# A Kronecker mixture of experts on one core: products in tiles of 32 rows, the bias on VectorE, and an inner tensor with its features innermost

## The edit

Up: each of the products by GA becomes four matmuls of 32 rows that read GA and an unmasked xd (now copied by ACT), and the product by GB becomes 32 matmuls of 32 rows that read GB in place, into two banks. DVE adds the two banks and the bias; the bias matmuls, ACT's copy of GB and DVE's mask are gone. PE's program of `kron_up` is unrolled. Gelu writes H with its 64 features innermost, so the second route's matmuls read it with a step of 64 elements. Down: PE reads H in place; the fold has 32 rows, comes one turn earlier, and py and pr have fewer buffers. The last quarter's recurrence is cut into two halves. Two DVE operations after the first gather and POOL's splitting of the bias are gone. `K["mn"]`, `K["foldn"]`, `K["half4"]`, `K["same"]` leave the table of constants.

```diff
@@ -769,15 +769,12 @@
     def scale_and_mask(dve):
         link = K["dve_chain"].on(dve)
         dve.wait_ge(s_pb, 64 * turn + 16 * cls)
-        link(nc.vector.tensor_scalar(pb[:, 0:NBK] if cls == 4 else prob[:], pb[:, 0:NBK], scale[:], None, ALU.mult))
-        if cls == 4:
-            for q in range(2):
-                link(nc.vector.tensor_scalar(prob[:, :, q], pb[:, 0:NBK], K["half4"][:, q:q + 1], None, ALU.mult))
+        link(nc.vector.tensor_scalar(prob[:], pb[:, 0:NBK], scale[:], None, ALU.mult))
...
@@ -844,14 +836,14 @@
 
     with Memory(nc, "up") as m:
         xm = space[:, 0, :].rearrange("p (j b o) -> p j b o", j=2, b=BPT)
-        xd = space[:, 1, :].rearrange("p (j b o) -> p j b o", j=2, b=BPT)
-        vd = space[:, 2:4, :].rearrange("p j (b k o) -> p j b k o", b=BPT, k=2)
-        gb = m.sb("gb", [P, 2, BPT, P])
+        xd = space[:, 1, 0:64 * BPT].rearrange("p (j b o) -> p j b o", j=2, b=BPT)
+        vd = space[:, 2, :].rearrange("p (j b k o) -> p j b k o", j=2, b=BPT, k=2)
+        sums = m.sb("sums", [P, 2, BANK])
         warm = m.sb("warm", [P, 1])
         px, pv = m.ps("px", [P, 2, BANK]), m.ps("pv", [P, 2, BANK])
-        ph = m.ps("ph", [P, 2, BANK])
-        s_fetch, s_xm, s_px, s_xd, s_pv, s_vd, s_ph, s_h, s_gb = (
-            m.sem(k) for k in ("fetch", "xm", "px", "xd", "pv", "vd", "ph", "h", "gb"))
+        ph = m.ps("ph", [P, 2, 2, BANK])
...
@@ -894,47 +886,47 @@
                     pe.wait_ge(s_xd, v + 1)
                     freed(pe, s_vd, v)
                     for b in range(BPT):
-                        last = nc.tensor.matmul(pv[:, i, b * P:(b + 1) * P], xd[:, i, b, :],
-                                                GA[:, bass.ds(v * W + 2 * b, 2), :].rearrange("p k o -> p (k o)"),
-                                                start=True, stop=True)
+                        for n in range(4):
+                            row = slice(32 * n, 32 * (n + 1))
+                            last = nc.tensor.matmul(pv[row, i, b * P:(b + 1) * P], xd[row, i, b, :],
+                                                    GA[row, v * W + 2 * b:v * W + 2 * b + 2, :].rearrange("p k o -> p (k o)"),
+                                                    start=True, stop=True)
                     last.then_inc(s_pv, 1)
                 v = s - 2
                 if live(v):
                     pe.wait_ge(s_vd, v + 1)
-                    pe.wait_ge(s_gb, v + 1)
-                    freed(pe, s_h, v)
-                    high, low = (piece.rearrange("p (o c) -> p o c", o=1) for piece in (bias[:, 0:E64], bias[0:E64, E64:P]))
-                    nc.tensor.matmul(ph[:, j, :], K["twice"][:], high.to_broadcast([P, 2 * BPT, E64]), start=True, stop=False)
-                    nc.tensor.matmul(ph[:, j, :], K["twice"][0:E64, :], low.to_broadcast([E64, 2 * BPT, E64]), start=False, stop=False)
+                    freed(pe, s_sum, v)
                     for b in range(BPT):
-                        for q in range(2):
-                            half = slice(E64 * q, E64 * (q + 1))
-                            for k in range(2):
-                                last = nc.tensor.matmul(ph[half, j, b * P:(b + 1) * P], gb[half, j, b, k * E64:(k + 1) * E64],
-                                                        vd[half, j, b, k, :], start=False, stop=(b, k) == (BPT - 1, 1))
+                        for k in range(2):
+                            for n in range(4):
+                                row, half = slice(32 * n, 32 * (n + 1)), slice(E64 * (n // 2), E64 * (n // 2 + 1))
+                                last = nc.tensor.matmul(ph[half, j, n % 2, b * E64:(b + 1) * E64], GB[row, v * W + 2 * b + k, :],
+                                                        vd[row, j, b, k, :], start=k == 0, stop=k == 1, skip_group_check=True)
                     last.then_inc(s_ph, 1)
-            turns.run(pe, step)
+
+            for s in range(Turns.COUNT + 2):
+                step(s, s % 2)
 
         @block.vector
         def _(dve):
             def step(s, j):
-                if live(s):
-                    dve.wait_ge(s_px, s + 1)
-                    freed(dve, s_pv, s)
-                    nc.vector.tensor_tensor(
-                        xd[:, j, :, :].rearrange("p b (n j) -> p b n j", n=4),
-                        px[:, j, 0:32 * BPT].rearrange("p (b o j) -> p b o j", b=BPT, o=1).to_broadcast([P, BPT, 4, 32]),
-                        K["mn"].rearrange("p (o n j) -> p o n j", o=1, n=4).to_broadcast([P, BPT, 4, 32]),
-                        ALU.mult).then_inc(s_xd, 1)
                 v, i = s - 1, (j + 1) % 2
                 if live(v):
                     dve.wait_ge(s_pv, v + 1)
                     freed(dve, s_ph, v)
                     nc.vector.tensor_tensor(
-                        vd[:, i, :, :, :].rearrange("p b k (m o) -> p (b k) m o", m=2),
-                        pv[:, i, :].rearrange("p (w m o) -> p w m o", w=W, m=1).to_broadcast([P, W, 2, E64]),
-                        prob[:, bass.ds(v * W, W), :].rearrange("p k (m o) -> p k m o", o=1).to_broadcast([P, W, 2, E64]),
+                        vd[:, i, :, :, :].rearrange("p b k o -> p (b k) o"),
+                        pv[:, i, :].rearrange("p (w o) -> p w o", w=W),
+                        prob[:, bass.ds(v * W, W)].rearrange("p (k o) -> p k o", o=1).to_broadcast([P, W, E64]),
                         ALU.mult).then_inc(s_vd, 1)
+                v = s - 2
+                if live(v):
+                    dve.wait_ge(s_ph, v + 1)
+                    freed(dve, s_h, v)
+                    nc.vector.tensor_tensor(
+                        sums[:, j, :].rearrange("p (b m o) -> p m b o", m=2, o=E64),
+                        ph[:, j, :, 0:E64 * BPT].rearrange("p m (b o) -> p m b o", o=E64),
+                        bias[:].rearrange("p (m b o) -> p m b o", m=1, b=1).to_broadcast([P, 2, BPT, E64]), ALU.add).then_inc(s_sum, 1)
...
@@ -942,16 +934,15 @@
             nc.scalar.activation(warm[:], K["ident"][:, 0:1], ACT.Gelu)
 
             def step(s, j):
-                v, i = s - 1, (j + 1) % 2
-                if live(v):
-                    freed(act, s_ph, v)
-                    nc.scalar.copy(gb[:, i, :, :].rearrange("p b c -> p (b c)"),
-                                   GB[:, bass.ds(v * W, W), :].rearrange("p c o -> p (c o)")).then_inc(s_gb, 1)
+                if live(s):
+                    act.wait_ge(s_px, s + 1)
+                    freed(act, s_pv, s)
+                    nc.scalar.copy(xd[:, j, :, :].rearrange("p b o -> p (b o)"), px[:, j, 0:32 * BPT]).then_inc(s_xd, 1)
                 v = s - 2
                 if live(v):
-                    act.wait_ge(s_ph, v + 1)
-                    nc.scalar.activation(H[:, :, bass.ds(v * W, W)].rearrange("p o w -> p w o"),
-                                         ph[:, j, :].rearrange("p (w o) -> p w o", w=W), ACT.Gelu).then_inc(s_h, 1)
+                    act.wait_ge(s_sum, v + 1)
+                    nc.scalar.activation(H[:, bass.ds(v * W, W), :],
+                                         sums[:, j, :].rearrange("p (w o) -> p w o", w=W), ACT.Gelu).then_inc(s_h, 1)
...
@@ -964,32 +955,36 @@
     TURNS = Turns.COUNT
     W = 4 * BPT
     with Memory(nc, "down") as m:
-        hs = m.sb("hs", [P, 2, 2 * BPT, E64])
         vs = m.sb("vs", [P, 2, 4 * BPT, 32])
         pys = m.sb("pys", [P, 2, 32 * BPT])
-        pv, py, pr = m.ps("pv", [P, 2, BANK]), m.ps("py", [P, 2, BANK]), m.ps("pr", [P, 2, BANK])
-        pre = m.ps("pre", [P, 2, BANK])
+        pv, py, pr = m.ps("pv", [P, 2, BANK]), m.ps("py", [P, BANK]), m.ps("pr", [P, 4, BANK])
+        pre = m.ps("pre", [P, BANK])
...
+        tiles = [(k * C, C) for k in range(NT - 1)] + [((NT - 1) * C + k * C // 2, C // 2) for k in range(2)]
+        tile_of = lambda a, k: a[:, tiles[k][0]:sum(tiles[k]), :]
         flat = lambda a, k: tile_of(a, k).rearrange("p n t -> p (n t)")
         back = lambda a: a[:, ::-1]
-
-        def ready(s, lag):
-
-            k, rest = divmod(s - lag - TB, TB)
-            return k if rest == 3 and 0 <= k < NT else None
-
-        END = TURNS + 3
+        bank = lambda k, g: pre[:] if k < NT - 1 else (pv[:, 0, :], pv[:, 1, :], pre[:])[(3 * k + g) % 3]
...
+            return [k for k in range(len(tiles)) if s - lag == (TB * k + TB + 2 if k < NT - 1 else TURNS + 1)]
...
+        END = TURNS + 2
...
-                if s < TURNS:
-                    if s >= 2:
-                        pool.wait_ge(s_pv, s - 1)
-                    at = first_row(s) * 2 * BPT
-                    nc.gpsimd.tensor_tensor(
-                        hs[:, s % 2, :, :], H[:, :, at:at + 2 * BPT].rearrange("p o w -> p w o"),
-                        K["zero"][:].rearrange("p (w o) -> p w o", w=1).to_broadcast([P, 2 * BPT, E64]), ALU.add).then_inc(s_hs, 1)
...
             def fold(v):
                 pe.wait_ge(s_pys, v + 1)
-                if v >= 2:
-                    pe.wait_ge(s_y, v - 1)
```

(104 more changed lines are left out.)

65 lines of the change are left out of this document (26 added, 39 removed).

## The program it belongs to

```python
def kmoe(x_flat, W_router, A, B, scale, bias, d_in1, d_in2, d_out1, d_out2, top_k):
    logits = x_flat @ W_router.T
    vals, idx = jax.lax.top_k(logits, top_k)
    probs = jax.nn.softmax(vals, axis=-1)
    xs = x_flat.reshape(-1, d_in1, d_in2)
    Ag = A[idx]
    Bg = B[idx]
    Y = jnp.einsum('nkoi,nij,nkpj->nkop', Ag, xs, Bg)
    out = jnp.einsum('nkop,nk->nop', Y, probs).reshape(-1, d_out1 * d_out2)
    return out * scale + bias
...
h = kmoe(x_flat, W_up, A_up, B_up, scale_up, bias_up, D1, D2, F1, F2, TOP_K)        # 32,32 -> 64,64
h = jax.nn.gelu(h, approximate=False)
y = kmoe(h, W_down, A_down, B_down, scale_down, bias_down, F1, F2, D1, D2, TOP_K)   # 64,64 -> 32,32
...
x = x + _L1_ffn_ref(_L1_cond_ref(x, ...), ...)
x = x + _L2_ffn_ref(_L2_cond_ref(x, ...), ...)
```

## Where the time went without the edit

| what | before |
|---|---|
| time, median of 3 runs | 819.53 us |
| the profiled execution's own time | 819.31 us |
| its span in the trace | 817.2 us |
| TensorE matmul (PE) busy | 707.7 us (87%) |
| TensorE weight load (PEld) busy | 523.0 us (64%) |
| VectorE (DVE) busy | 452.1 us (55%) |
| ScalarE (ACT) busy | 365.7 us (45%) |
| GpSimd (POOL) busy | 273.0 us (33%) |
| first matmul of `kron_up` to its last | 360.25 to 426.4 us of the span |
| first matmul of the second route | 427.77 us |
| first matmul of `down_scan`'s products | 468.07 us |
| start of the next stage's first matmul | 555.28 us |

### Its profile

One profiled execution on the slowest core, in us unless ns is written; L12 is line 12 of the kernel. 1 busy time (PEld: TensorE's weight loads), 2 busy tenths in 40 slices (PEclk: granted clock), 3 DMA queues, 4 the chain that ended last, 5 costly groups with the idle time before them and its releaser, 6 DMA issues. The chain is left out here.

```text
span 817.2 us, 19347 instructions
## 1 busy us (share of the span) xinstructions
PE 707.7 (87%) x7937; PEld 523.0 (64%) x7937; DVE 452.1 (55%) x939; ACT 365.7 (45%) x683; POOL 273.0 (33%) x396
## 2 busy tenths in 40 slices
PE   4999799999999973569997789989689958999988
PEld 2566477777777743558877777736268746656544
DVE  3566768878976734554432735873023324465664
ACT  2667677876877711533330703561024311223232
POOL 5889609686940000033320143422720060000000
PEclk9999999999999975879998999978879978799999
DMA  6450062131000001020000020007321020403225
GB/s 215 110 159 1 1 188 73 53 103 53 1 0 1 1 1 32 8 106 2 0 1 2 18 78 4 4 1 280 116 61 39 26 55 8 104 26 79 81 57 122
DMA packets 28687, 46.42 MB, mean 57 GB/s; under 512 B 4321, under 2 KB 15585, under 8 KB 27969
## 3 DMA queue, kind: packets, MB, share of 16 engines
q1 hardware_dynamic: 27584, 43.22, 18.6%
q0 software_dynamic: 1024, 2.10, 0.9%
HBM read 40.06 MB, written 5.25 MB: 55 GB/s over the span
## 5 line engine op out<-in xcount | busy, mean ns | idle before, releaser
L544 DVE TENSOR_TENSOR front_hlo<-front_a,front_hhi 128x512 fp32r<-128x512 f32 x144 | 113.5, 790 | 52.7 <-ACT front_hhi L451 50.8
L444 ACT ACTIVATE front_a<-front_up,front_b 128x512 f32<-128x512 f32 x144 | 99.0, 688 | 34.3 <-PE front_up L296 24.8
L451 ACT CAST front_hhi<-front_a 128x512 fp32r<-128x512 f32 x144 | 88.0, 611 | 0.0
L294 PE MATMUL front_y<-front_hhi,front_whi 128*128 128x512 f32 x144 | 59.5, 413 | 8.0 <-DVE front_hlo L544 8.0
L294 PE MATMUL front_up<-front_thi,front_whi 128*128 128x512 f32 x144 | 63.5, 441 | 2.1 <-DVE front_tlo L499 2.1
L295 PE MATMUL front_up<-front_tlo,front_whi 128*128 128x512 f32 x144 | 58.2, 404 | 0.0
L296 PE MATMUL front_up<-front_thi,front_wlo 128*128 128x512 f32 x144 | 58.1, 403 | 0.0
L296 PE MATMUL front_y<-front_hhi,front_wlo 128*128 128x512 f32 x144 | 57.4, 399 | 0.0
L295 PE MATMUL front_y<-front_hlo,front_whi 128*128 128x512 f32 x144 | 57.3, 398 | 0.0
L1011 POOL TENSOR_TENSOR down_hs<-kron_H,zero 128x512 f32<-128x512 f32 x16 | 21.1, 1324 | 77.8 <-POOLq L62 52.4
L1687 PE MATMUL back_y<-back_hb,sorted_ew 128*128 128x512 f32 x80 | 41.6, 605 | 2.3 <-DVE back_hb L1870 2.3
(11 more groups left out here) (325 smaller groups left out, 1634.7 us busy)
## 6 DMA issues: line engine op xcount, KB each, us to landing
front_gate<-gate_rows SPq DMA_DIRECT2D x8, 1024.0 KB, 15.0
back_gate<-gate_rows SPq DMA_DIRECT2D x8, 1024.0 KB, 11.9
front_raw<-in_e_w SPq DMA_DIRECT2D x9, 512.0 KB, 4.4
sorted_w<-in_e_wp SPq DMA_DIRECT2D x8, 544.0 KB, 8.0
front_raw<-in_k_tab SPq DMA_DIRECT2D x4, 1024.0 KB, 4.8
kdn_wdown<-in_k_wdown SPq DMA_DIRECT2D x1, 2048.0 KB, 8.5
by_slot<-down_blank SPq DMA_DIRECT2D x1, 1472.0 KB, 7.6
from_slot<-sorted_yT SPq DMA_DIRECT2D x5, 256.0 KB, 2.3
```

The source lines that it names most:

```text
L294: nc.tensor.matmul(out, left[0], right[0], start=start, stop=False)
L444: nc.scalar.activation(a[:, u % 3, :], up[:, u % 3, :], ACT.Gelu_apprx_tanh, bias=b1[:, u % UNITS:u % UNITS + 1]).then_inc(s_act, 1)
L451: nc.scalar.copy(hhi[:, u % 3, :], a[:, u % 3, :]).then_inc(s_hi, 1)
L544: tt(hlo[:, u % 3, :], a[:, u % 3, :], hhi[:, u % 3, :].bitcast(F32), ALU.subtract).then_inc(s_lo, 1)
```

## A guess before measuring

PE was taken to bound the kernel where the change acts, by work in the up stage and by instruction arrival where unrolled. Terms -7 - 5 - 5 - 1.5 + 1.5 = -17 us gave 802.5 us, range 788 to 814.

## On the chip

Change in run time: +1.4%.

The changed kernel takes 831.92 us (median of four runs, 826.63 to 835.04) against 820.56 us for the kernel before, measured beside it: a ratio of 1.0141, 95% interval 1.0108 to 1.0174. It is slower by 11 us, outside the predicted range of 788 to 814 us and on the other side.

The account below looks back on a forecast made before the run.

Parts of the forecast that it names:

- against that I put 1.5 us for the second route: Second route: its 14.19 us of products, reading H with a step of 256 bytes, were to lose 1.5 us.
- the strongest way to a slower kernel: Stepped reads double the route's 14.19 us, up turns take 4.0 us or worse, clock falls: about 826 us; slower held 0.08.
- the 10 us of the down stage and the tail: Down stage: 4 us from fold and projections, 1 us from POOL's copy; tail: 5 us from overlapping halves and earlier fold.
- the arrival of instructions: Up stage, unrolled: PE's 256 instructions arrive in 3.73 us, which sets the turn, though its work wants some 2.3 us.
- where 3.7 had been put: Up stage: sixteen turns falling from 3.96 to 3.73 us each were to save 3.7 us.
- The head and the last turns: Up stage, its beginning and end: an estimated saving of 3 us.
- where 7 had been put: Whole up stage: 3.7 us from its turns and 3 us from head and last turns, taken as 7 us saved.
- the cheaper fold: Down stage: same record count, cheaper fold, and projections' pauses that find instructions waiting, together 4 us saved.
- POOL's first copy: Start of the down stage: 1 us saved for this copy.
- where 1.5 had been forecast: Smaller constants and the two dropped DVE operations were to save 1.5 us.

## Afterwards

### Why the prediction was wrong

**The main cause is the second route's stepped read of H.** The changed layout keeps 64 features next to each other, so each of the route's 128 fp32 matmuls streams 128 elements that stand 256 bytes apart. Its products take 28.03 us in place of 14.19, +13.84 us. That edit alone, put into the kernel before, made it 1.0185 times as long (834.79 us against 819.17); taken out of the changed kernel, by reading adjacent elements, it left 0.9945 (813.67 us). The clock is no rival: the products took 28.03 us at a granted clock of 1.00 in the one kernel and of 0.94 in the changed one. Measured by step in one kernel, 32 records take 1.8 us at steps of 4 and 8 bytes, 3.6 us at 16 bytes and 3.5 us at 256 bytes.

The Trainium skill, SBUF — State Buffer, Specifications (TRN2), says that SBUF is read in lines of 16 bytes and that full bandwidth needs at least two hits to a line. By that rule the measured jump at 16 bytes is where it should be, and 8 bytes are free, as the trace has it.

**The step of the prediction that failed** is the term "against that I put 1.5 us for the second route". The prediction saw the stepped read, and named its doubling as the strongest way to a slower kernel, but as a likeliest case it took a tenth of it, with nothing in the rows behind the 1.5 us. Put 13.8 us in its place and the forecast becomes -4.7 us, 815 us; the 10 us of the down stage and the tail that did not come (below) and the 4.1 us that the tail and the stage behind it lost lead to 829 us. The measured time is 831.92 us; the other 3 us are of the size of the 2.5 us that no stage of the change explains (below). The way to a slower kernel that the prediction held at 0.08 and 826 us had three conditions: the doubled read, up turns of 4.0 us or worse, and a clock that falls with PE's idle time. The doubling came whole, the turns came at 3.94 us in the mean of the profiled execution (3.64 to 3.80 in five others), and the clock fell where the next stage starts. But the doubling needed neither of the others: alone it cost 15.6 us. Tied to them, its chance was set too low.

**The mechanism of the up stage was read rightly, and its size in part by luck.** The forecast was that its turn, unrolled, would follow the arrival of instructions, 3.73 us, and not its work. With 0.64 us more of matmul time in a turn it stayed at 3.6 us, and with a quarter of the instructions left out it fell to 3.0 us. But the rate is no constant: the mean of twelve full turns was 3.94 us in the profiled execution, and 3.64 to 3.80 us in five other kernels with the same up stage. Against 3.96 us before, that is 0.3 us of gain in the one and 1.8 to 3.8 us in the others, where 3.7 had been put. What sets the rate of one execution is not shown. The head and the last turns gave 2.8 us, where 3 had been put. The stage took 64.4 us after 67.5 in the profiled execution, and 60.6 to 62.4 us in the five others, a gain of 3 to 7 us where 7 had been put.

The Trainium skill, Runtime: NRT & Kernel Launch, Instruction fetch mechanics, says that instructions come in blocks of 256 and that the cost is mostly hidden. The traces agree on the block (between two pauses stand some 127 matmuls and as many loads) and not on the cost: the pauses are 0.5 to 1.4 us each, and they set the turn in the up stage.

**The down stage and the tail were forecast at -5 us each; the stage gave next to nothing and the tail lost.** In most turns the stage already went by the arrival of its 256 instructions; the cheaper fold (0.38 us, before 1.33) left their number as it was, so PE only waited longer. At the stage's end the fold does not count either: PE waits 3.27 us before the last one, for ACT's copy, which stands behind the third quarter's Ln.

```profile
543.43 0.42 PE L1036 MATMUL down_pr<-down_pys,ident 32*32 32x32 f32 x32 [3.27 <-ACT down_pys L1172]
```

From the first product to the last addition it took 67.3 to 69.6 us in five kernels with the new program, 69.2 before, and 66.8 us with the program of before that reads H in place. Up to 1.6 us of such a difference is the granted clock of the first two turns' products (3.68 us at 0.50 in the changed kernel, 2.08 us at 1.00 in the last one). POOL's first copy was put at 1 us; from the second gather's first matmul to the first product it was 20.1 us before and 19.9 in the changed kernel, 19.1 to 19.8 in five others without the copy. The tail got longer, 19.6 us after 18.0, and 19.9 to 20.3 us in six other kernels with the same tail. The timeline of ACT in the changed kernel shows where: the last half's gate, the Exp that belongs to the quarter before, the first half's Ln.

```profile
550.36 0.47 ACT L1148 ACTIVATE tables_space<-down_pre,down_b 128x256 f32<-128x256 f32 x1
...
552.14 0.63 ACT L1160 ACTIVATE kron_rows<-kron_rows 128x512 f32<-128x512 f32 x1
...
554.60 0.42 ACT L1156 ACTIVATE tables_space<-tables_space 128x256 f32<-128x256 f32 x1
```

In the kernel before, the same two events, gate and Ln:

```profile
544.18 0.69 ACT L1161 ACTIVATE tables_space<-down_pre,down_b 128x512 f32<-128x512 f32 x1 [1.59 <-PE down_pre L1037]
...
546.18 0.63 ACT L1170 ACTIVATE tables_space<-tables_space 128x512 f32<-128x512 f32 x1
```

It was 2.0 us from gate to Ln and is 4.2 us, which is more than the 1.6 us that the tail lost: the way to that gate got 1.7 us shorter, and from Ln to the end of the recurrence it is 9.8 us after 8.8. The 2.2 us arise because the last quarter now comes three turns after the third instead of four and meets the third's Exp on ACT, with a load of tables on either side. That this order is the reason is read from the trace and was not tried by itself. What was tried is the whole: with the down stage's old program in the changed kernel the time went from 1.0141 to 1.0066 of before (823.58 us), with the tail back at 18.0 us.

**A term that the prediction did not have** lies behind the tail. The matmuls that PE repeats there to fill its idle time end 5.8 us before the next stage, where it had been 1.2 us. The next stage's first 32 matmuls ran at a granted clock of 0.50, the lower level of 1.2 GHz, where before they had 0.65 in the mean. They took 1.5 us longer and what follows another 1.0. In the other five kernels with the new tail and the same repeats they took the same 6.96 to 6.97 us, after 5.7 to 5.9 us of idle time. With three more repeats PE was idle 0.65 us, and from the next stage's first matmul to the first row sent it was 13.1 us again, from 15.5, in one execution.

**Sum.** Up to the route the changed kernel is 6.2 us ahead in the profiled executions, the route puts it 7.6 us behind, the gather and the down stage add 0.3 us, the tail and the start of the next stage at the lower clock 4.1 us, and 2.5 us come in the rest, where nothing was changed and nothing was found. That rest took 251.4 us after 248.9, and 248.0 to 251.0 us in the eight other kernels, the two without the changed down stage and tail at 249.5 and 250.0, so it may well be chance. So may part of the 3.15 us ahead of the up stage, where 1.5 had been forecast: that stage started at 357.1 us in the changed kernel, at 356.0 to 359.8 in seven others with the same code up to there, and at 360.3 and 359.6 in the two with the code of before. The changed kernel with H laid out as before had its route back at 14.2 us but took 1.0045 of before (824.15 us), and the kernel of 0.9945 computes other scores, so a kernel that computes the reference and gains is not shown here. Adjacent reads, or H laid out as before, together with the down stage's old program were not tried.

### What to carry to other kernels

Before changing a tensor's layout, list every matmul that streams it and write down the byte step of its innermost axis: a reader far from the change can double. Where a pause for "issue" comes about every 256 instructions (a matmul record and its load are two), count instructions, not columns; smaller tiles buy nothing unless they also lower the count. When a stage is made to end earlier, look at what the in-order engines still hold of the work before it, and at how long PE stands idle behind it.

### What the runs showed of the hardware

- A moving fp32 operand read at steps of 4 or 8 bytes takes 1.8 us for 32 records of 64 rows and 128 columns; at 16, 32, 64, 128 and 256 bytes it takes 3.4 to 3.7 us, at a granted clock of 1.00 throughout. The jump is whole at 16 bytes and the records behind it are at full speed at once.
- PE's unrolled program of small matmuls got 256 instructions in 3.6 to 3.9 us, as means of twelve turns in six kernels; single turns took 3.2 to 4.2 us. Four turns whose matmuls were busy 3.3 us (0.46 + 1.72 + 1.16) took 3.62 to 3.66 us, no longer than those with 2.7 us (0.46 + 1.08 + 1.16); four of 192 instructions took 2.97 us in the mean.
- In the up stage's products by GA, four tiles of 32 rows side by side lost nothing: 32 records of 32 rows and 128 columns took 1.08 us, where 8 records of 128 rows and 128 columns had taken 1.16 us.
